# Attention scores as half-array products of all 128 tokens, and a reordered opening

## The chip, the cores and the metric

The kernel runs on one core of a Trainium2 chip. Time is the device time of one execution in microseconds (us), lower is better. TensorE (PE) multiplies, its weight loads are listed as an engine of their own (PEld); VectorE (DVE) reduces, transposes in blocks and adds; ScalarE (ACT) applies functions and copies out of the accumulator banks; GpSimd (POOL) does elementwise work; SyncE (SP) starts most of the transfers.

## The reference

Cross attention with a layer norm ahead of it, for 32 batches of 512 tokens of 512 features, and a context of 77 rows per batch; 16 heads of 64.

```python
xs = layernorm(state, ln_gamma, ln_beta)
xc = layernorm(context, ln_gamma, ln_beta)
q = split_heads(xs @ Wq + bq)
k = split_heads(xc @ Wk + bk)
v = split_heads(xc @ Wv + bv)
scores = jnp.einsum('bhqd,bhkd->bhqk', q, k) * scale
attn = jax.nn.softmax(scores, axis=-1)
o = jnp.einsum('bhqk,bhkd->bhqd', attn, v)
o = o.transpose(0, 2, 1, 3).reshape(B, S, N_HEADS * D_ATT)
out = o @ Wo + bo
return out + state
```

Everything is float32.

## The kernel before

There are two stages. The first (`project_context`, up to about 240 us of the span) normalises the context, projects all keys and values and writes them to memory. The second (`attend`) goes through the batches. Order is written out by hand, engine by engine; there is no scheduler. Batches 0 and 1 are written out as calls `batch(0, 0)` and `batch(1, 1)`, the other 30 run in a loop as `batch(b, 2)`; the second argument is `past`.

Projections are taken in three passes (lines 38 to 40): each operand is split into a high and a low part, and high x high, high x low and low x high are summed. One query projection `project_queries` is 4 x 3 products of 128x128 weights and 512 columns; an output unit of `output` is 3 such products. Queries of two heads at a time, a pair, come out as one tile of 128 rows (64 of the one head, 64 of the other) by 512 tokens. `PAIRS` is 8.

A batch has eight slots p = 0 to 7. In slot p TensorE projects the queries of pair p (those of pair 7 at the end of slot 6) and computes the scores of pair p - 1 (in slot 0: of pair 7 of the batch before). Slots 1 and 2 hold a value block each, `weigh_values`, in which the probabilities of four pairs of the batch before are multiplied with the values; the others hold output units of the batch before.

Scores have two forms. The full form, `scores` (line 1102), takes 128 rows: the queries of 128 tokens of both heads are the weights, and the keys `k_s` of the pair, 154 columns with zeros in the quarters that would mix the heads, move through. It is four products of two token tiles per bank, and after two of them the half is announced; it waits for the exponentials of the pair before half by half. The quarter form, `scores_by_head` (line 1085), uses tiles of 64 rows and 64 columns: 16 products of 77 columns, one bank per head, both banks being announced at the end. Its wait `scores_may_begin` asks for all exponentials of the pair before; it stands ahead of the last three products of the query projection in front. Products of float32 operands run as two passes each, so a profile shows twice as many records. `SPLIT_PAIRS` says for which pairs the quarter form is used: none in batch 0, pairs 0 to 3 in batch 1, 0 to 2 in the loop.

Per pair the other engines follow: VectorE takes the negated row maxima (`maxima`, line 892), ScalarE the exponentials with their sums (`exponentials`, line 1015, eight instructions), VectorE the reciprocals (line 909), GpSimd multiplies (`divide`, line 812), VectorE transposes the probabilities of the pair before (line 902). ScalarE also adds the bias to the queries (line 1002) and makes the high parts of the attention output, VectorE the low parts (`output_low`, line 916).

The x of the next batch is prepared on the side: statistics (lines 136 to 145, wait for the transfer of `x_in`), normalisation, transposition, scale and shift, rounding to the high part (line 173), low part (line 181). The second x (batch 1) goes through `second_x` on VectorE at the end of slots 0 to 6 of batch 0, and is transposed on TensorE behind the scores of slot 2; the third x is loaded once the second is split.

## Time and profile before

| | |
|---|---|
| median of 3 runs | 2106.62 us (2105.91 to 2108.54) |
| the profiled execution | 2108.45 us |
| its span, first to last instruction | 2106.1 us |
| mean granted clock of TensorE | 0.998 |
| TensorE busy | 2083.1 us, 99% |
| VectorE, ScalarE, GpSimd busy | 61%, 48%, 32% |

Busy is the time in which an engine has at least one instruction in work; products on TensorE overlap, so distances between starts say what one costs. A record of the timeline gives start and duration, the line of the program, what is written and read, the tile of the array (rows*columns of weights), the shapes and how many alike follow each other.

### The profile page before, as it was taken

The numbers are of one execution on the slowest core, as the hardware profiler recorded it, in microseconds if no ns is written. First come the engines' busy times: TensorE is split into PE (matmuls) and PEld (weight loads), VectorE is DVE, ScalarE is ACT, GpSimd is POOL, SyncE is SP. The second block draws the span as 40 slices with busy tenths as digits, with TensorE's granted clock in tenths as the row PEclk, the third lists the DMA queues.
The fourth block names the chain that finished last, engine by engine and source line by source line (L and its number), as shares of the span: only waits on it lengthen the run. The fifth ranks groups of instructions, "written<-read, shape, count | busy, mean of one in ns | idle before, by whom it ended". The sixth has DMA issues, their size and how long they took to land.

```text
span 2106.1 us, 63218 instructions
## 1 busy us (share of the span) xinstructions
PE 2083.1 (99%) x23822; PEld 1747.2 (83%) x23822; DVE 1281.8 (61%) x2730; ACT 1021.2 (48%) x4737; POOL 677.0 (32%) x793
## 2 busy tenths in 40 slices
PE   8999989999999999999999999999999999999999
PEld 7888868888888888888888888888888888888887
DVE  7333566666666666666666666666666666666643
ACT  3322255544555555555544555555555554555552
POOL 2000233333333333333333333333333333333331
PEclk9999999999999999999999999999999999999999
DMA  7342334343343444444343433443343343434421
GB/s 265 130 140 99 99 78 105 93 104 92 97 101 93 105 110 103 100 101 104 91 110 85 103 95 99 105 110 101 100 103 98 97 105 85 108 88 101 110 64 56
DMA packets 184723, 217.54 MB, mean 103 GB/s; under 512 B 51376, under 2 KB 113840, under 8 KB 184688
## 3 DMA queue, kind: packets, MB, share of 16 engines
q1 hardware_dynamic: 176144, 196.89, 36.6%
q10 hardware_dynamic: 8544, 20.19, 2.5%
q8 instruction: 22, 0.36, 0.1%
q14 instruction: 13, 0.11, 0.0%
HBM read 131.81 MB, written 53.74 MB: 88 GB/s over the span
## 4 chain that ended last, share of the span: by engine, by line
PE 97%; DVE 1%; ACT 1%; DMA 1%; issue 0%; SPq 0%; POOL 0%; ACTq 0%; DVEq 0%
PE bank L38 26%; PE bank L40 25%; PE bank L39 25%; PE bank L1115 9%; PE bank L1102 8%; PE bank L1085 3%; ACT prob L1015 1%; DMA x_in<-in_x 1%; PE bank L550 0%; DVE x_stats L136 0%; DVE o_s L173 0%; DVE x_s L181 0%; PE bank L1157 0%; PE bank L610 0%; DMA spare<-in_ctx 0%
## 5 line engine op out<-in xcount | busy, mean ns | idle before, releaser
L812 POOL TENSOR_TENSOR prob<-prob,recip 128x308 f32<-128x308 f32 x512 | 384.8, 762 | 1103.9 <-DVE recip L909 1103.9
L1015 ACT ACTIVATE prob<-bank,neg_max 128x77 f32<-128x77 f32 x2048 | 632.2, 335 | 209.1 <-DVE neg_max L892 209.0
L1002 ACT ACTIVATE q_s<-bank,bq_c 128x512 f32<-128x512 f32 x256 | 176.2, 688 | 686.0 <-PE bank L40 665.4
L1015 ACT ACTIVATION_READ_ACCUMULATOR prob<-bank,neg_max 128x1 f32 x2048 | 439.9, 215 | 0.0
L38 PE MATMUL bank<-wo_s,o_s 128*128 128x512 f32 x1024 | 421.5, 412 | 0.0
L892 DVE TENSOR_REDUCE neg_max<-bank 128x4 f32<-128x308 f32 x512 | 232.6, 475 | 288.3 <-PE bank L1102 258.9
L40 PE MATMUL bank<-wo_s,o_s 128*128 128x512 f32 x1024 | 400.2, 391 | 0.0
L39 PE MATMUL bank<-wo_s,o_s 128*128 128x512 f32 x1024 | 399.8, 390 | 0.0
L38 PE MATMUL bank<-x_s,wq_s 128*128 128x512 f32 x992 | 394.0, 397 | 3.8 <-ACT prob L1015 3.8
L40 PE MATMUL bank<-x_s,wq_s 128*128 128x512 f32 x992 | 386.4, 390 | 0.0
L39 PE MATMUL bank<-x_s,wq_s 128*128 128x512 f32 x992 | 386.3, 389 | 0.0
L902 DVE STREAM_TRANSPOSE pT_s<-prob 128x768 f32<-128x768 f32 x256 | 247.9, 968 | 0.6 <-POOL prob L812 0.6
L38 PEld LDWEIGHTS bank<-x_s,wq_s 128*128 128x128 f32 x992 | 186.1, 188 | 52.0 <-issue 15.3
L40 PEld LDWEIGHTS bank<-wo_s,o_s 128*128 128x128 f32 x1024 | 192.2, 188 | 43.7
L38 PEld LDWEIGHTS bank<-wo_s,o_s 128*128 128x128 f32 x1024 | 192.4, 188 | 37.4 <-issue 0.3
L39 PEld LDWEIGHTS bank<-wo_s,o_s 128*128 128x128 f32 x1024 | 192.7, 188 | 34.3
L40 PEld LDWEIGHTS bank<-x_s,wq_s 128*128 128x128 f32 x992 | 186.2, 188 | 39.9
L39 PEld LDWEIGHTS bank<-x_s,wq_s 128*128 128x128 f32 x992 | 186.3, 188 | 36.9
L909 DVE RECIPROCAL recip<-sums 128x4 f32<-128x4 f32 x512 | 84.0, 174 | 199.6 <-ACT prob L1015 186.0
L1102 PEld LDWEIGHTS bank<-k_s,q_s 128*128 128x128 f32 x1296 | 187.8, 189 | 19.4 <-issue 4.2
L1102 PE MATMUL bank<-k_s,q_s 128*128 128x154 f32 x1296 | 197.3, 294 | 4.4 <-ACT prob L1015 4.4
L1115 PE MATMUL bank<-pT_s,v_r 32*64 32x128 f32 x12288 | 193.8, 274 | 3.7 <-issue 2.8
(93 smaller groups left out, 2234.1 us busy)
## 6 DMA issues: line engine op xcount, KB each, us to landing
v_r<-v_scratch SPq DMA_DIRECT2D x128, 256.0 KB
x_bo<-in_x SPq DMA_DIRECT2D x32, 1024.0 KB, 5.8
out<-o_out SPq DMA_DIRECT2D x128, 256.0 KB, 2.1
x_in<-in_x SPq DMA_DIRECT2D x124, 256.0 KB, 4.1
x_n<-x_in SPq DMA_DIRECT2D x480, 64.0 KB, 2.0
k_in<-k_scratch SPq DMA_DIRECT2D x32, 308.0 KB, 3.2
v_scratch<-spare ACTq DMA_DIRECT2D x19, 512.0 KB, 3.1
k_scratch<-spare ACTq DMA_DIRECT2D x32, 256.0 KB, 2.0
```

Of the source, the lines that this page charges most:

```text
L38: nc.tensor.matmul(out, s_hi, m_hi, start=first, stop=False)
L39: nc.tensor.matmul(out, s_hi, m_lo, start=False, stop=False)
L40: return nc.tensor.matmul(out, s_lo, m_hi, start=False, stop=last)
L812: pool.tensor_tensor(pr, pr, rc[:, :, None].to_broadcast([P, 4, KEYS]), ALU.mult).then_inc(probs_ready, 1)
L892: nc.vector.tensor_reduce(neg_max[:, p % 2, :, h] if heads else neg_max[:, p % 2, 2 * h:2 * h + 2, :].rearrange("p t a -> p (t a)"), ps_s[ ...
L902: nc.vector.transpose(pT_s[:, p].rearrange("p t a k -> p (t a k)"), prob[:, p % 2].rearrange("p t a k -> p (t a k)")).then_inc(probs_trans ...
L909: nc.vector.reciprocal(recip[:, *part], sums[:, *part]).then_inc(recip_ready, 1)
L1002: nc.scalar.activation(q_s[:, p % 2, :].rearrange("d (t q i) -> d q t i", t=QT, q=QUADS), ps_proj[p % 2][:, :].rearrange("d (q t i) -> d q ...
L1015: last = nc.scalar.activation(prob[:, p % 2, t, a, 0:KEYS], ps_s[h][:, n * KEYS:(n + 1) * KEYS], ACT.Exp, bias=neg_max[:, p % 2, t, a:a + ...
L1085: mm = nc.tensor.matmul(ps_s[a][toks, t * KEYS:(t + 1) * KEYS], query_tile(p, t)[head, toks], k_s[head, p, cols], start=True, stop=True)
L1102: mm = nc.tensor.matmul(ps_s[h][:, (t % 2) * W2:(t % 2 + 1) * W2], query_tile(p, t), k_s[:, p, :], start=True, stop=True)
L1115: mm = nc.tensor.matmul(banks[q][a * DH:(a + 1) * DH, s * P:(s + 1) * P].rearrange("d (t i) -> d t i", t=QT), v_r[rows, j, p, a, :], pT_s[ ...
```

## The change

The parameter `parts` of `scores_by_head` says into how many parts the 128 tokens of a tile are cut. It was fixed at two (64 tokens); now it is one, 64 rows by 128 tokens, 8 products of 77 columns, except in slots 5 and 6 of batch 1. `SPLIT_PAIRS` becomes 8 for batch 1 and the loop, so all pairs there go by head, and the maxima, exponentials, reciprocals and divisions of these pairs take the layout by head. Where no query projection with the wait stands in front (slots 0 and 7), `scores_may_begin` is called on its own.

In batch 0 `second_x` moves from the end of the slot to just behind the maxima, its steps come one or two slots later, and the transpositions on TensorE follow the scores of slot 3. In batch 1 the statistics of the third x move from slot 0 to the end of slot 1, its first two normalisations to slot 2, and the queries of pair 3 are projected ahead of the second value block.

```diff
-        SPLIT_PAIRS = [0, 4, 3]
+        SPLIT_PAIRS = [0, 8, 8]
...
-                    divide(b - 1, 7, False)
+                    divide(b - 1, 7, by_head(past, 7))
...
-                    if p == 1 and not last:
+                    if p == 1 and past != 1 and not last:
                         x_inverse_deviation(pool, g, b + 1)
                     divide(b, p - 1, by_head(past, p - 1))
+                    if p == 1 and past == 1:
+                        x_inverse_deviation(pool, g, b + 1)
...
-                if p == 0:
+                if p == 1:
                     x_statistics(nc, dve, g, 1, range(QT))
                     x_aggregate(nc, dve, g, 1)
-                if p in (2, 3):
-                    shift_second_x(2 * p - 4)
-                    shift_second_x(2 * p - 3)
+                if p == 2:
+                    x_normalise(nc, dve, g, 1, range(QT))
                 if p == 4:
+                    for c in range(DC):
+                        shift_second_x(c)
+                if p == 5:
                     x_round(nc, dve, g, 1, range(DC))
-                if p in (5, 6):
-                    x_low(dve, g, 1, [2 * p - 10, 2 * p - 9], x_split_g if p == 5 else x_split_v)
+                if p in (6, 7):
+                    x_low(dve, g, 1, [2 * p - 12, 2 * p - 11], x_split_g if p == 6 else x_split_v)
...
                         maxima(*one, by_head(past, one[1]))
+                    if past == 0:
+                        second_x(p)
                     if two:
...
-                    if p == 1 and past == 0:
-                        x_normalise(nc, dve, g, 1, range(QT))
                     if one:
                         reciprocals(*one, by_head(past, one[1]))
-                    if p == 0 and past and not last:
+                    if p == 0 and past >= 2 and not last:
                         x_statistics(nc, dve, g, b + 1, range(QT))
...
-                    if p == 0 and past and not last:
+                    if p == 0 and past >= 2 and not last:
                         normalise_x(b + 1, range(0, 2))
                     if p in (1, 2) and past >= 1:
                         output_low(b - 1, p - 1)
+                    if p == 1 and past == 1:
+                        x_statistics(nc, dve, g, b + 1, range(QT))
+                        x_aggregate(nc, dve, g, b + 1)
+                    if p == 2 and past == 1:
+                        normalise_x(b + 1, range(0, 2))
...
-            def scores_by_head(p):
+            def scores_by_head(p, parts=1):
...
-                        for c in range(2):
-                            toks = slice(c * DH, (c + 1) * DH)
+                        for c in range(parts):
+                            toks = slice(c * P // parts, (c + 1) * P // parts)
...
-                    if p < 7 and not (past == 0 and p == 0):
+                    if p < 7 and not (past == 0 and p == 0) and not (past == 1 and p == 3):
                         project_queries(b, p, past == 0, one if one and by_head(past, one[1]) else None)
                     if one and by_head(past, one[1]):
-                        scores_by_head(one[1])
+                        if p in (0, PAIRS - 1):
+                            scores_may_begin(*one)
+                        scores_by_head(one[1], 2 if past == 1 and p in (5, 6) else 1)
                     elif one:
                         scores(*one, past == 0)
-                    if p == 2 and past == 0:
+                    if p == 3 and past == 0:
                         for c in range(DC):
                             transpose_second_x(c)
+                    if p == 2 and past == 1:
+                        project_queries(b, 3, False, (b, 2) if by_head(past, 2) else None)
                     if p in (1, 2) and past >= 1:
                         weigh_values(b - 1, p - 1, past == 1)
```

The lines of the program move by up to eleven: scores by head are on line 1091 afterwards, the full form on 1108, the value block on 1121, the maxima on 896.

TensorE in the loop, the scores of pair 7 in slot 0, between the last products of a projection and the first of the output; before:

```order
L40 MATMUL bank<-x_s,wq_s 128x512
L1093 ISA
L1101 ISA
L1102 MATMUL bank<-k_s,q_s 128x154 x4
L38 MATMUL bank<-wo_s,o_s 128x512
```

and after:

```order
L40 MATMUL bank<-x_s,wq_s 128x512
L1077 ISA
L1082 ISA
L1091 MATMUL bank<-k_s,q_s 128x77 x8
L38 MATMUL bank<-wo_s,o_s 128x512
```

Four products of 154 columns over all rows have become eight of 77 columns over half of them; the same happens in slots 4 to 7, and in slots 1 to 3 eight such products take the place of sixteen of 64x77.

TensorE in slots 2 and 3 of batch 1; `pT_s,v_r` is the value block, `wo_s,o_s` the output. Before:

```order
L1085 MATMUL bank<-k_s,q_s 64x77 x16
L1115 MATMUL bank<-pT_s,v_r 64x128 x96
L38 MATMUL bank<-x_s,wq_s 128x512
...
L40 MATMUL bank<-x_s,wq_s 128x512
L1085 MATMUL bank<-k_s,q_s 64x77 x16
L38 MATMUL bank<-wo_s,o_s 128x512
```

and after:

```order
L1091 MATMUL bank<-k_s,q_s 128x77 x8
L38 MATMUL bank<-x_s,wq_s 128x512
...
L40 MATMUL bank<-x_s,wq_s 128x512
L1121 MATMUL bank<-pT_s,v_r 64x128 x96
L1091 MATMUL bank<-k_s,q_s 128x77 x8
L38 MATMUL bank<-wo_s,o_s 128x512
```

The twelve products of the queries of pair 3 have gone ahead of the value block, and the scores of pair 2 follow it directly.

VectorE in slots 5 and 6 of batch 0, with the rounding and low parts of the second x (`o_s`/`x_s` of lines 173 and 181). Before, from the end of slot 4:

```order
L909 RECIPROCAL recip<-sums 128x4 x2
L173 CAST x_s<-x_in 128x512 x4
L892 TENSOR_REDUCE neg_max<-bank 128x4 x2
L902 STREAM_TRANSPOSE pT_s<-prob 128x768
L887 COPY k_s<-k_in 64x2x77 x2
L909 RECIPROCAL recip<-sums 128x4 x2
L181 TENSOR_TENSOR x_s<-x_in,x_s 128x512 x2
L892 TENSOR_REDUCE neg_max<-bank 128x4 x2
```

and after, from the start of slot 5:

```order
L896 TENSOR_REDUCE neg_max<-bank 128x4 x2
L173 CAST x_s<-x_in 128x512 x4
L906 STREAM_TRANSPOSE pT_s<-prob 128x768
L891 COPY k_s<-k_in 64x2x77 x2
L913 RECIPROCAL recip<-sums 128x4 x2
L896 TENSOR_REDUCE neg_max<-bank 128x4 x2
L181 TENSOR_TENSOR x_s<-x_in,x_s 128x512 x2
L906 STREAM_TRANSPOSE pT_s<-prob 128x768
```

The work for x stood between the reciprocals and the next maxima; it stands between the maxima and the transposition now.

## Rows read from the trace of the kernel before

**Rows 1.** The page, part 1: busy time, share of the span, instructions.
```profile
PE 2083.1 (99%) x23822; PEld 1747.2 (83%) x23822; DVE 1281.8 (61%) x2730; ACT 1021.2 (48%) x4737; POOL 677.0 (32%) x793
```

**Rows 2.** TensorE's waits up to 408 us: us, times, longest.
```profile
PE bank L1102 <- ACT prob L1015: 4.4, 9, 1.7
PE bank L38 <- ACT prob L1015: 3.8, 2, 3.4
```

**Rows 3.** Busy by stretch: us, PE, PEld, DVE, ACT, POOL, PEclk, DMA share, GB/s.
```profile
286.00:298.00 12.00, 7.69 (x246) 6.19 (x236) 9.68 (x24) 6.08 (x28) 2.60 (x4) 0.87 0.13 32
408.00:2040.00 1632.00, 1632.00 (x20470) 1370.20 (x20469) 1047.04 (x2256) 849.95 (x4091) 587.40 (x681) 1.00 0.40 100
```

**Rows 4.** Timeline of TensorE, full form: start, us, line, names, tile, shapes, count.
```profile
1003.44 0.39 PE L40 MATMUL bank<-x_s,wq_s 128*128 128x512 f32 x1
...
1004.12 0.39 PE L40 MATMUL bank<-x_s,wq_s 128*128 128x512 f32 x1
1004.35 1.21 PE L1102 MATMUL bank<-k_s,q_s 128*128 128x154 f32 x8
1005.29 0.50 PE L38 MATMUL bank<-wo_s,o_s 128*128 128x512 f32 x1
1005.62 0.39 PE L39 MATMUL bank<-wo_s,o_s 128*128 128x512 f32 x1
```

**Rows 5.** Timeline of TensorE, quarter form (pair 2).
```profile
1054.60 0.39 PE L40 MATMUL bank<-x_s,wq_s 128*128 128x512 f32 x1
1054.91 0.76 PE L1085 MATMUL bank<-k_s,q_s 64*64 64x77 f32 x32
1055.61 0.50 PE L38 MATMUL bank<-wo_s,o_s 128*128 128x512 f32 x1
1055.95 0.40 PE L39 MATMUL bank<-wo_s,o_s 128*128 128x512 f32 x1
```

**Rows 6.** Timeline of TensorE, a value block.
```profile
1049.06 2.98 PE L1115 MATMUL bank<-pT_s,v_r 32*64 32x128 f32 x192
```

**Rows 7.** Weight loads by line and form: count, busy us, mean ns, idle.
```profile
L1102 PEld LDWEIGHTS bank<-k_s,q_s 128*128 128x128 f32 x1296 | 187.8, 189 | 19.4 <-issue 4.2 <-ACT prob L1015 2.9
...
L1115 PEld LDWEIGHTS bank<-pT_s,v_r 32*64 32x64 f32 x12288 | 177.8, 131 | 10.4 <-issue 4.0 <-DVE o_s L916 1.2
L1085 PEld LDWEIGHTS bank<-k_s,q_s 64*64 64x64 f32 x3008 | 57.6, 133 | 33.3 <-issue 33.3
```

**Rows 8.** One line's products: ns min/median/max, first and last start, tile.
```profile
L1085 PE MATMUL bank<-k_s,q_s x3008: 223/227/332, 284.3 to 2034.0; 64*64 64x77 f32 x188
```

**Rows 9.** Timelines around pairs 5 and 6: scores of TensorE, exponentials of ScalarE.
```profile
1018.75 1.21 PE L1102 MATMUL bank<-k_s,q_s 128*128 128x154 f32 x8
...
1023.23 1.21 PE L1102 MATMUL bank<-k_s,q_s 128*128 128x154 f32 x8
...
1019.99 0.33 ACT L1015 ACTIVATE prob<-bank,neg_max 128x77 f32<-128x77 f32 x1 [0.27 <-DVE neg_max L892]
...
1022.10 0.36 ACT L1015 ACTIVATE prob<-bank,neg_max 128x77 f32<-128x77 f32 x1
```

**Rows 10.** Timeline of TensorE in batches 0 and 1; in brackets idle before, releaser.
```profile
264.24 0.68 PE L1102 MATMUL bank<-k_s,q_s 128*128 128x154 f32 x4
...
279.03 0.76 PE L1102 MATMUL bank<-k_s,q_s 128*128 128x154 f32 x4 [0.28 <-ACT prob L1015]
...
293.66 0.47 PE L38 MATMUL bank<-x_s,wq_s 128*128 128x512 f32 x1 [3.38 <-ACT prob L1015]
...
296.58 5.29 PE L1115 MATMUL bank<-pT_s,v_r 32*64 32x128 f32 x192 [0.93 <-DVE o_s L916]
```

**Rows 11.** Timeline of VectorE in batches 0 and 1.
```profile
265.28 1.91 DVE L173 CAST x_s<-x_in 128x512 fp32r<-128x512 f32 x4
...
285.12 2.47 DVE L136 BATCH_NORM_STATS2 x_stats<-x_in 128x6 f32<-128x512 f32 x4 [1.57 <-DMA x_in<-in_x]
...
294.04 2.48 DVE L916 TENSOR_TENSOR o_s<-bank,o_s 128x512 fp32r<-128x512 f32 x4 [0.31 <-ACT o_s L1025]
```

More of the change, by code:

```diff
@@ L835, in _ @@
             batch(B - 1, 2, True)
-            divide(B - 1, 7, False)
+            divide(B - 1, 7, by_head(2, 7))
             residual(B - 1, range(QT))
@@ L965, in batch @@
                         add_residual(b - 2, 3, False)
-                    if p == 0 and past and not last:
+                    if p == 0 and past >= 2 and not last:
                         normalise_x(b + 1, range(0, 2))
@@ L973, in batch @@
                         turn_x(b + 1)
-                    if past == 0:
-                        second_x(p)
                     if p == 6 and past and not last:
@@ L984, in _ @@
             add_residual(B - 2, 2, False)
-            maxima(B - 1, 7, False)
+            maxima(B - 1, 7, by_head(2, 7))
             transpose_probs(B - 1, 6, False)
-            reciprocals(B - 1, 7, False)
+            reciprocals(B - 1, 7, by_head(2, 7))
             add_residual(B - 2, 3, False)
@@ L1045, in _ @@
                 batch(b, 2)
-            exponentials(B - 1, 7, False, False)
+            exponentials(B - 1, 7, False, by_head(2, 7))
             output_high(B - 1, 0, ps_end)
@@ L1185, in _ @@
                 batch(b, 2)
-            scores(B - 1, 7, False)
+            scores_may_begin(B - 1, 7)
+            scores_by_head(7)
             output(B - 2, OUT_UNITS[0])
```

## The prediction

> **What bounds the kernel now.** I read the page's busy times first, then TensorE's waits, then its timeline. TensorE is busy for 99% of the span [rows 1]. The reader should distrust that figure, since overlapping products count as busy, and so look at the waits: up to 408 us TensorE lost 4.4 + 3.8 us to ScalarE's exponentials [rows 2] (the other waits of that stretch are in the context phase or under 1.5 us), and from 408 to 2040 us it is busy in every one of 1632 us, at full clock [rows 3]; the list of waits is empty for that stretch. So from the second pass of the loop on, TensorE's own instruction stream is the time, each microsecond taken from it or added to it counts thirty times, and VectorE, ScalarE, GpSimd and the DMAs have slack. The opening, batches 0 and 1, is the one place where waits can be saved.
>
> **The price of the two forms of scores today.** Ordinary products of 512 columns follow each other every (1004.12 - 1003.44)/3 = 0.227 us [rows 4]. With the full form (four products of 128 rows, each run as two passes, so 8 records) the start of the last product before the scores and the start of the second one after it are 1005.62 - 1004.12 = 1.50 us apart; two ordinary steps off, one pair of heads costs **1.05 us**. The quarter form (16 products of 64x64, 32 records) gives 1055.95 - 1054.60 = 1.35, less 0.45: **0.90 us** [rows 5]. The second number has parts, and the new form needs them one by one. The scores start 1054.91 - 1054.60 - 0.227 = 0.08 us late: the array runs empty where the tile size changes. The block lasts 0.76 us from first start to last end, and one record lasts 0.227 us (the median) [rows 5, 8], so the last starts 0.53 us after the first. Then comes the array time of the last, another 0.1 us of emptying, and the next product of 512 takes 0.50 instead of 0.39 us [rows 5]: its 128 columns of weights, normally loaded under the product before, are loaded in the open, **0.11 us**. The records of weight loads say the same: 189 ns for 128 columns, 133 for 64, so 56 ns for 64 columns [rows 7]. They also say that rows don't matter: 32 rows and 64 columns take 131. In the quarter form the first load costs 0.05 us, and the other (0.53 - 0.05) = 0.48 us are 7 steps of 0.069 us, in each of which all four tiles do one product. A load of 64 columns (0.056) fits under that step, so the products set it.
>
> **The new form.** 8 products of 64 rows by 128 tokens by 77 keys, 16 records, two row tiles side by side, so 8 steps as before. Moving columns and steps are those of the quarter form; but each step now has a load of 128 columns per tile, 0.11 us by the rows above, and I take it that a tile can do no more than its next load while its present product runs. The step is the longer of 0.069 and 0.11: the loads set it. The new form costs 0.90 + 0.055 (first load twice as wide) + 7 x (0.110 - 0.069) = **1.24 us**: 0.20 more than the full form, 0.345 more than the quarter form. That no row shows this tile is the main uncertainty. Bounds from rows: below, 8 steps of 0.069 with nothing run empty, 0.55 us; above, the loads of the two row halves one after the other, 16 steps of 0.11, 2.1 us. I take the load-bound step because the loads of the value block (32 rows, 64 columns) overlap across tiles (192 of them in 2.98 us is 0.0155 each [rows 6], far under 0.056), which speaks against the upper end, while every change of tile size in rows 4 to 6 shows the array emptied, against the lower.
> The Trainium skill, page "TensorE: Matmul & The Clock Gate", section "LDWEIGHTS (loading the stationary operand)", says that a load takes its columns over 1.2 GHz and that rows don't matter, 32x128 like 128x128. That is 107 ns, an estimate from the page; the trace agrees with 0.11, and the sum by the page's figure would be some 5 us lower.
>
> **Per batch of the loop.** Before, pairs 0 to 2 have the quarter form and 3 to 7 the full one. After, all eight have the new form: 3 x 0.345 + 5 x 0.197 = 2.02 us. Pairs 0 and 1 stand ahead of a value block, where the array is emptied anyway, but that holds for quarter and new form alike, so their difference is the same. 30 batches: **+60.6 us**. Batches 0 and 1 change too: four pairs from quarter to new (+1.38), two from full to quarter (pairs 4 and 5 of batch 1, -0.30), two from full to new (+0.39), and pair 7 of batch 0 (+0.20): **+1.7 us**.
>
> **Waits in the loop.** By head, TensorE may begin a pair only when all exponentials of the pair before are done, not half of them. The shortest pitch is between pairs 5 and 6: scores start at 1018.75 and 1023.23, and the last exponential begins at 1022.10 and ends at 1022.46 [rows 9]: 0.8 us to spare. VectorE's maxima, GpSimd's division and ScalarE's exponentials begin that much later in each pair, which nobody waits for. The new form lengthens the chain by about 0.35 us and the pitch by 0.2: covered. Pair 7 gets such a wait too, but follows pair 6 at more than twice this pitch. The divisions of GpSimd and the maxima have the same sizes in either layout: nothing. SP's instructions stand as before.
>
> **Batch 0.** Two scores that nothing disturbs are 12 x 0.227 + 1.05 = 3.8 us apart; from 264.24 to 279.03 [rows 10] three slots took 14.8, 4.9 each. Why: VectorE does its work for the second x after the reciprocals, when ScalarE has finished, and the next maxima queue behind it, as with the rounding of 1.91 us at 265.28 [rows 11]. Now that work stands ahead of the transposition, while ScalarE runs its eight exponentials (1019.99 to 1022.46, 2.5 us, in a quiet slot [rows 9]), and is hidden by them: -3.4 us for three slots. The statistics, which wait for x_in, move behind the first maxima, which frees the 1.7 us wait of pair 1 and some of the next: -2. The turn into batch 1 (exponentials late for the last products of its first query) gives -1. Sum -6.4. What would be late next is the matmul stream itself, 3.8 us a slot, and a few tenths where all four shifts fall in one slot.
>
> **Batch 1.** VectorE waits for the third x until 285.12 and does its statistics ahead of the maxima of pair 0 [rows 11], which costs TensorE 3.4 us at 293.66, then 0.9; the clock falls to its lower level (mean 0.87 over 286 to 298 [rows 3]) and a value block takes 5.29 instead of 2.98 us [rows 6, 10]. Now the first value block runs without it, but the statistics (2.47 us) and the aggregation stand behind the low parts of the output (2.48 us [rows 11]), ahead of the maxima of pair 1. I put TensorE's wait at the last three products of query 3, which are ahead of the second value block: scores of pair 1 end about 2 us before VectorE reaches their maxima, then 2.5 us of exponentials: 3 us idle. Behind that the second low parts (2.5 us) and now four normalisations, which I count at about as much, hold up the maxima of pair 2: about 1.8 us more. Against 4.3 of waiting and 2.3 of slow clock now, I take -2.5 us; bounds 0 and -6.6. The two batches together: **-8.9 us**, bounds 0 and -14.
>
> **Sum.** 60.6 + 1.7 - 8.9 = +53.4 us. The profiled run took 2108.45 us with a span of 2106.1; the median of the three timed runs is 2106.62, half a microsecond from the span. I add to the median: **2160 us**. With a load of 0.105 to 0.115 us (+-8 us) and the bounds of the opening this case spans 2147 to 2176.
>
> **Rivals.**
> *Products set the step* (0.069 us as in the quarter form, loads hidden). The new form would cost 0.90 + 0.055 = 0.95: -0.10 for each full pair, +0.05 for each quarter one, -0.35 a batch, -10.5 in 30, and -9 in the opening: 2087. This is the rival on the other side; it decides if a load of 128 columns in a half array needs under 0.069 us. For it: 32 loads of the quarter form fit in 0.53 us. Against it: those have 64 columns each. The same page of the Trainium skill, "Measured speedup vs the span model", counts packed products as one duration and about 4 ns for each further tile, with no term for loads; by that rule it would come out this way.
> *No emptying between 128 and 64 rows with all 128 columns in use.* Then loads at both ends are hidden: 8 x 0.11 = 0.88, which is -0.17 for five full pairs, -0.02 for pair 2, and about +0.18 for the two ahead of a value block (where the quarter form adds only 0.70, since 0.1 of emptying and 0.1 of load are paid there anyway): -0.5 a batch, about 2082. With a step of 0.069 as well, 0.55 a pair, -3 a batch: some 2003.
> *Loads of the two halves one after the other*: 2.1 us a pair, 5 x 1.07 + 3 x 1.22 = 9.0 a batch, +270: about 2370.
> *The rearranged opening alone tells*, the forms being equal: 2098.
>
> **How the numbers follow.** Load-bound step, as forecast: 0.67. Product-bound: 0.15. No emptying: 0.08, with the faster step 0.03. Halves in turn: 0.04. Forms equal: 0.03. A measurement of this kernel tells about 0.2%, 4 us, from no change. Faster is 0.28, within 0.2% 0.01, slower 0.71. The forecast's own range, 2147 to 2176, holds some 0.6; to leave out no more than 2 in 10 it must reach to the product-bound case: 2080 to 2178.
>
> **What will show it.** Weight loads of the new scores: 189 ns each, 16 a pair, and steps between groups of two records of 0.11 us (right) or 0.07 (wrong). The start-to-start distance over a pair with two ordinary steps off: 1.24, not 0.95 or 0.88. A loop pass of 59.6 us instead of 57.6, with no TensorE waits in it. Pitch of scores in batch 0 near 3.8 us; a wait of about 3 us ahead of the last products of query 3 of batch 1. Wrong would be a pass under 57.6, or waits at pair 6 for the exponentials.

## The result, and the profile after

The changed kernel takes **2162.1 us** (median of 4 runs, 2161.3 to 2162.82), the kernel before beside it 2106.33 (4 runs, 2105.91 to 2108.54): a ratio of 1.0263, 95% interval 1.0247 to 1.028, or +55.8 us. Forecast were +53.4. The profiled execution took 2161.66 us with a span of 2159.8. That of before lies 2.1 us above its median, so the spans differ by 53.7 us, two less than the medians; distances inside a trace are free of this.

Page of the kernel after, part 1 (beside [rows 1]):

```profile
PE 2139.4 (99%) x23590; PEld 1752.5 (81%) x23590; DVE 1270.2 (59%) x2730; ACT 1023.6 (47%) x4737; POOL 677.4 (31%) x793
```

TensorE grew by 56.3 us of busy time with 232 records fewer; VectorE, ScalarE and GpSimd stayed within 12 us of what they were. The windows view (columns as in [rows 3]) says that it is TensorE's stream again:

```profile
286.00:298.00 12.00, 8.63 (x238) 7.04 (x237) 6.28 (x18) 5.08 (x22) 5.08 (x6) 1.00 0.09 27
408.00:2040.00 1632.00, 1632.00 (x19323) 1333.33 (x19322) 1006.20 (x2188) 821.65 (x3947) 569.93 (x660) 1.00 0.39 97
```

From 408 to 2040 us TensorE is busy in every microsecond, as before, at full clock. In 286 to 298 us the granted clock is 1.00 where it was 0.87 [rows 3]. Now one pair in the new form, TensorE's timeline of after (to be read as [rows 4, 5]):

```profile
417.18 0.39 PE L40 MATMUL bank<-x_s,wq_s 128*128 128x512 f32 x1
417.50 1.12 PE L1091 MATMUL bank<-k_s,q_s 64*128 64x77 f32 x16
418.55 0.50 PE L38 MATMUL bank<-wo_s,o_s 128*128 128x512 f32 x1
418.88 0.39 PE L39 MATMUL bank<-wo_s,o_s 128*128 128x512 f32 x1
```

418.88 - 417.18 - 0.454 = **1.246 us** a pair; forecast 1.24. The block lasts 1.12 us; less one record of 0.279 that leaves 0.84 for the distance of the first start from the last. The starts of the single records in the trace (medians over 146 pairs from 500 to 1600 us) say how it divides: they come two by two, 0.007 us apart, one for each row half, with a first step of 0.171 us and six of 0.11. The first step is 0.06 longer than the others. The records by form, products first, then loads (count, busy us, mean ns, idle before):

```profile
L1091 PE MATMUL bank<-k_s,q_s 64*128 64x77 f32 x3952 | 276.5, 279 | 0.0
```
```profile
L1091 PEld LDWEIGHTS bank<-k_s,q_s 64*128 64x128 f32 x3952 | 239.7, 187 | 86.9 <-issue 86.9
```

A load of 128 columns is recorded with 187 ns in a half array too (full array 189 [rows 7]). The pass of the loop, from one first value block of a batch to the next, in after:

```profile
1000.47 2.98 PE L1121 MATMUL bank<-pT_s,v_r 32*64 32x128 f32 x192
...
1060.04 2.98 PE L1121 MATMUL bank<-pT_s,v_r 32*64 32x128 f32 x192
```

59.57 us. In before such a block starts at 991.50 and the next at 1049.06 [rows 6]:

```profile
991.50 2.98 PE L1115 MATMUL bank<-pT_s,v_r 32*64 32x128 f32 x192
```

57.56 us, so +2.01 a pass (forecast +2.02). The same block marks out where the difference of the spans arises: in batch 2 it starts at 343.80 after and 349.78 before, in batch 31 at 2072.79 and 2021.02.

```profile
343.80 2.98 PE L1121 MATMUL bank<-pT_s,v_r 32*64 32x128 f32 x192
...
2072.79 2.98 PE L1121 MATMUL bank<-pT_s,v_r 32*64 32x128 f32 x192
```
```profile
349.78 2.98 PE L1115 MATMUL bank<-pT_s,v_r 32*64 32x128 f32 x192
...
2021.02 2.98 PE L1115 MATMUL bank<-pT_s,v_r 32*64 32x128 f32 x192
```

So -5.98 us up to the loop's first block, +57.75 in 29 passes (29 x 2.01 = 58.3), +1.9 behind it: +53.7.

The opening, TensorE in batch 1 of after (in brackets idle before and releaser):

```profile
279.92 2.98 PE L1121 MATMUL bank<-pT_s,v_r 32*64 32x128 f32 x192
...
292.18 0.47 PE L38 MATMUL bank<-x_s,wq_s 128*128 128x512 f32 x1 [3.01 <-ACT prob L1021]
...
293.05 2.98 PE L1121 MATMUL bank<-pT_s,v_r 32*64 32x128 f32 x192
...
304.19 0.47 PE L38 MATMUL bank<-x_s,wq_s 128*128 128x512 f32 x1 [1.02 <-ACT prob L1021]
```

The 3.01 us stand ahead of the last products of query 3, where the prediction put 3 us, and a second wait of 1.02 follows a slot later. The second value block takes 2.98 us, not 5.29 [rows 10]. VectorE (its timeline, after) shows both moves: the rounding of the second x stands behind the maxima, and the statistics of the third x end just before the maxima for which the 3.01 us wait:

```profile
262.31 0.83 DVE L896 TENSOR_REDUCE neg_max<-bank 128x4 f32<-128x308 f32 x2
263.06 1.93 DVE L173 CAST x_s<-x_in 128x512 fp32r<-128x512 f32 x4
...
286.08 2.46 DVE L136 BATCH_NORM_STATS2 x_stats<-x_in 128x6 f32<-128x512 f32 x4
288.94 0.83 DVE L896 TENSOR_REDUCE neg_max<-bank 128x4 f32<-128x308 f32 x2
```

### The profile page after: what moved, and what is told of

Same layout as the page of the kernel before. It is cut to its first block, busy times and chain, and to the rows that moved or that the text cites. A ratio compares the mean times of both kernels' runs of the same rounds, so it can differ in the third digit from the quotient of the medians.

```text
span 2159.8 us, 62754 instructions
## 1 busy us (share of the span) xinstructions
PE 2139.4 (99%) x23590; PEld 1752.5 (81%) x23590; DVE 1270.2 (59%) x2730; ACT 1023.6 (47%) x4737; POOL 677.4 (31%) x793
## 4 chain that ended last, share of the span: by engine, by line
PE 87%; DVE 1%; ACT 1%; issue 0%; ACTq 0%; DVEq 0%
PE bank L38 24%; PE bank L40 21%; PE bank L39 21%; PE bank L1091 12%; PE bank L1121 9%; ACT prob L1021 1%; DVE x_stats L136 0%; DVE o_s L920 0%; DVE neg_max L896 0%; PE bank L1108 0%; DVE x_in L865 0%; DVE x_n L846 0%; DVE pT_s L906 0%; PE bank L1163 0%; DVE x_s L173 0%
## 5 line engine op out<-in xcount | busy, mean ns | idle before, releaser
L896 DVE TENSOR_REDUCE neg_max<-bank 128x4 f32<-128x308 f32 x512 | 220.5, 471 | 383.3 <-PE bank L1091 380.7
L1091 PEld LDWEIGHTS bank<-k_s,q_s 64*128 64x128 f32 (+1 forms) x4016 | 241.0, 186 | 87.6 <-issue 87.6
L1091 PE MATMUL bank<-k_s,q_s 64*128 64x77 f32 (+1 forms) x4016 | 278.1, 279 | 0.0
```

The costliest lines, as they stand in the source:

```text
L896: nc.vector.tensor_reduce(neg_max[:, p % 2, :, h] if heads else neg_max[:, p % 2, 2 * h:2 * h + 2, :].rearrange("p t a -> p (t a)"), ps_s[ ...
L1091: mm = nc.tensor.matmul(ps_s[a][toks, t * KEYS:(t + 1) * KEYS], query_tile(p, t)[head, toks], k_s[head, p, cols], start=True, stop=True)
```

## The experiments

Each time is the median of the executions whose number is given; where none is given, it is a single execution, and executions of one kernel differ by up to 4.8 us. Two questions. First, what sets the 1.24 us: **loads** of 128 columns (the theory), the **products** themselves, or the layout by head with its waits. Second, what the **opening** gives, and whether it adds to the forms.

### The two halves of the change

`e1_opening_only`: the changed kernel, with before's forms.

```diff
-        SPLIT_PAIRS = [0, 8, 8]
+        SPLIT_PAIRS = [0, 4, 3]
...
-                        scores_by_head(one[1], 2 if past == 1 and p in (5, 6) else 1)
+                        scores_by_head(one[1], 2)
```

> The reordered opening alone, with the forms of scores of the kernel before (quarter form for pairs 0 to 3 of batch 1 and 0 to 2 of the loop, full form elsewhere). My theory: the opening is worth 9 us and independent of the forms, so about 2097 us; one pass of the loop stays 57.56 us. Rival, the gain of the opening hangs on the new form: 2106 us.

2102.03 us (10 runs; before beside it 2106.41 in 16), ratio 0.9981 (0.9972 to 0.9991): -4.4 us, half of the -8.9 forecast. The pass is 57.56, as it had to be. Its first block of batch 2 starts at 342.44, 7.3 us earlier than in before's trace. The traces flatter the edit: the profiled execution of before took 2.0 us more than its median here, that of e1 1.0 us less, and the two spans differ by 6.9 us. There is also a kind of wait that the prediction had no term for, "issue" (columns: total, times, longest):

```profile
PE bank L1121 <- issue: 2.4, 2, 1.3
PE bank L1091 <- issue: 2.2, 2, 1.3
```

4.6 us of it here, 1.3 of them in batch 1 at 297.16; before has 2.8 and after 2.7.

`e2_forms_only`: before, with the new form and nothing rearranged.

```diff
-        SPLIT_PAIRS = [0, 4, 3]
+        SPLIT_PAIRS = [0, 8, 8]
...
-                        for c in range(2):
+                        for c in range(parts):
...
+                        if p in (0, PAIRS - 1):
+                            scores_may_begin(*one)
+                        scores_by_head(one[1], 2 if past == 1 and p in (5, 6) else 1)
```

> The new form for all pairs of batch 1 and the loop (quarter form in slots 5 and 6 of batch 1), with the opening of the kernel before. My theory: 2.01 us more in each of 30 passes and 1.7 in batches 0 and 1: about 2168 us, pass 59.57 us. Rival, the reordered opening costs something that the form is blamed for: below 2160 us.

2165.85 us (4 runs), ratio 1.0279 (1.0261 to 1.0296): +59.4, with a pass of 59.59. The forms are the whole loss. The loop alone should give 30 x 2.03 = 61, so by the medians the two opening batches gave back 1.5 instead of costing 1.7. The trace shows a shorter wait there (TensorE, then VectorE, of `e2_forms_only`):

```profile
291.42 0.47 PE L38 MATMUL bank<-x_s,wq_s 128*128 128x512 f32 x1 [1.01 <-ACT prob L1015]
```
```profile
282.90 2.44 DVE L136 BATCH_NORM_STATS2 x_stats<-x_in 128x6 f32<-128x512 f32 x4
```

The statistics of the third x begin at 282.90 and wait for nothing; in before they waited for the transfer until 285.12 [rows 11], and the wait of 3.38 [rows 10] has become 1.01. It would be natural to put this down to the new forms, but the traces do not allow it. The windows of 250 to 254 us, before, then `e2_forms_only` (seventh number: the granted clock):

```profile
250.00:254.00 4.00, 4.00 (x21) 3.98 (x22) 2.89 (x9) 2.91 (x17) 2.45 (x4) 0.57 0.66 90
250.00:254.00 4.00, 4.00 (x29) 3.65 (x29) 2.81 (x9) 2.82 (x17) 2.54 (x4) 1.00 0.72 102
```

Up to here both kernels run the same code. In before's profiled execution the clock was at its lower level for 3.4 us, which cost 1.7, and everything behind came later by that much: SyncE issued the transfer of the third x at 277.10, in e2 at 275.36. So 1.7 of the 2.2 us by which the statistics begin earlier are a difference of two executions. In all, the clock was low for 10.2 us of the opening in before's trace and for 3.4 in e2's, and half of the difference, 3.4 us, is as much as the 3.4 by which e2's loop begins earlier (its first block starts at 346.36). That the forms shorten the wait is therefore not shown. By the medians the rearrangement gives 2165.85 - 2162.1 = 3.75 us on top of the new forms and 4.4 alone; within what executions differ by, that is the same.

### What sets the step

`e5_cols128` and `e6_cols154`: the same loads, more moving columns. The scores of the second head are then taken over overlapping columns and are not those of the reference.

```diff
+    WIDE = 128
...
-                            mm = nc.tensor.matmul(ps_s[a][toks, t * KEYS:(t + 1) * KEYS], query_tile(p, t)[head, toks],
-                                                  k_s[head, p, cols], start=True, stop=True)
+                            mm = nc.tensor.matmul(ps_s[a][toks, t * KEYS:t * KEYS + WIDE], query_tile(p, t)[head, toks],
+                                                  k_s[head, p, a * (W2 - WIDE):a * (W2 - WIDE) + WIDE], start=True, stop=True)
```

> The kernel after, each product of scores by head streaming 128 columns of keys instead of 77; what is too much is overwritten by the next tile. The second head gets a window of columns that is not its own, so its scores are not those of the reference; the work is the same otherwise. My theory, loads of 128 columns set the step of 0.11 us: 128 columns take 0.108 us (as in the value block) and are still hidden, so 2162 us as before. Rival, products set the step: 0.04 us more in each of 8 steps, 0.32 a pair, +77 us, 2240 us.

2175.32 us. TensorE's timeline of `e5_cols128`:

```profile
1041.96 0.39 PE L40 MATMUL bank<-x_s,wq_s 128*128 128x512 f32 x1
1042.28 1.16 PE L1092 MATMUL bank<-k_s,q_s 64*128 64x128 f32 x16
...
1043.71 0.39 PE L39 MATMUL bank<-wo_s,o_s 128*128 128x512 f32 x1
```

A pair costs 1043.71 - 1041.96 - 0.454 = 1.296 us, 0.05 above the 1.246 of 77 columns. If columns set the step, two thirds more of them would have lengthened all of the steps (the rival's 2240 us). The steps did not move: the starts of the records are 0.213 us apart in the first step and 0.112 in the other six, against 0.171 and 0.111 in after. So nearly all of the 0.05 lies in the first step of the block, which does grow with the columns; the expectation had no term for it, and 8 x 0.05 x 30 is the 12 us, of 13, by which it missed.

`e6_cols154` (the same edit with `WIDE = 154`):

> As the run with 128 columns, but 154 columns (the second head's scores are not those of the reference). A product of 154 columns takes 0.131 us in the full form. My theory: now the products set the step, 0.131 instead of 0.1115, 0.16 us a pair, +38 us, about 2200 us. Rival, loads and products of a tile do not overlap at all but add up: 0.107 + 0.131 a step, over 2350 us.

2217.28 us.

```profile
1043.59 0.39 PE L40 MATMUL bank<-x_s,wq_s 128*128 128x512 f32 x1
1043.91 1.32 PE L1092 MATMUL bank<-k_s,q_s 64*128 64x154 f32 x16
...
1045.49 0.39 PE L39 MATMUL bank<-wo_s,o_s 128*128 128x512 f32 x1
```

1.446 us a pair, +0.20: now the columns do count. By the starts of the records 0.06 of it is the first step again (0.235), and the other six take 0.131 instead of 0.111, which makes 0.12. So the step is the longer of load and product, and the crossing lies between 128 and 154 columns; 77 is well on the side of the loads. The first step, forgotten again, is 0.06 x 240 = 15 of the 17 us of the miss.

`e7_all_rows`: the same eight loads of 128 columns and 77 moving columns, but over all 128 rows, so that two products can no longer run side by side.

```diff
-                                                  k_s[head, p, cols], start=True, stop=True)
+                                                  k_s[:, p, cols], start=True, stop=True)
```

(and `query_tile(p, t)[:, toks]` for the other operand).

> The kernel after, but each product of scores by head uses all 128 rows (the rows of the other head meet zeros), so the result is the same, there is no change of the tile size and no two tiles side by side: 16 records of 77 columns one after the other. My theory: a load of 128 columns sets the step of each, 16 x 0.11 = 1.76 us a pair against 1.24, +0.52 x 240 = +125 us, about 2287 us. Rival, products of 77 columns set it: 16 x 0.067 = 1.07 us, about 2121 us.

2306.24 us, pass 64.24.

```profile
1045.85 0.39 PE L40 MATMUL bank<-x_s,wq_s 128*128 128x512 f32 x1
1046.08 1.90 PE L1091 MATMUL bank<-k_s,q_s 128*128 128x77 f32 x16
...
1048.09 0.39 PE L39 MATMUL bank<-wo_s,o_s 128*128 128x512 f32 x1
```

The block is 1.90 us; less 0.27 for one record, over 15 steps, 0.109 each. Eight steps of 0.11 became sixteen: in the new form the loads of the two row halves do overlap. The run also shows what the change of tile size costs: the first score starts 0.23 us after the product before it, at ordinary pitch, where the new form starts after 0.32. The Trainium skill says the same in "TensorEngine Tiling (Array Packing)", section "Key Properties": tiles load weights and multiply in parallel, and a change of the tiling mode empties the array; the blocks of 1.90 and 1.12 us put 0.78 us on the first, the two starts 0.09 us on the second.

`e8_head_after_head`: the new form with its loops exchanged, four products of one head, then four of the other.

```diff
-                for t in range(QT):
-                    for a in range(2):
+                for a in range(2):
+                    for t in range(QT):
```

> The kernel after, with the eight products of a pair in another order: the four of the first head, then the four of the second, instead of the heads in turn. My theory: two tiles run side by side only where their products alternate in the program; now 16 steps of 0.11 us follow each other, about 2.1 us a pair instead of 1.24, +0.88 x 238 = +210 us, about 2372 us. Rival, each tile has a queue of its own and the order doesn't matter: 2162 us.

2292.55 us, a miss by 80 against the expectation of no overlap.

```profile
1000.29 0.39 PE L40 MATMUL bank<-x_s,wq_s 128*128 128x512 f32 x1
1000.61 1.62 PE L1091 MATMUL bank<-k_s,q_s 64*128 64x77 f32 x16
...
1002.50 0.40 PE L39 MATMUL bank<-wo_s,o_s 128*128 128x512 f32 x1
```

1.756 us a pair: 0.51 more than alternating heads, not 0.88. The block less one record, 1.34 us, is 12 steps of 0.11 and not 15, so the second head begins when the first is about half through. The starts of the records say the same: up to 0.506 us there are five, one at a time, then two series of 0.11 us run side by side. Some records are started ahead of their turn, but not eight. Alternating is worth 0.51 x 8 x 30 = 122 us, of the 130 by which this run is longer than the changed kernel.

### Better forms, and a wait that was not expected

The quarter form is the cheapest per pair, so the question was whether it beats both kernels everywhere.

`e3_quarter_all_but_6`: quarter form for all pairs of batch 1 and the loop except pair 6, which keeps the full one.

```diff
-        SPLIT_PAIRS = [0, 8, 8]
+        SPLIT_PAIRS = [(), (0, 1, 2, 3, 4, 5, 7), (0, 1, 2, 3, 4, 5, 7)]
...
-                        if p in (0, PAIRS - 1):
-                            scores_may_begin(*one)
-                        scores_by_head(one[1], 2 if past == 1 and p in (5, 6) else 1)
+                        scores_by_head(one[1], 2)
```

(Two things not printed above: the wait ahead of pair 7 stands before the last three products of the first query projection, and the last pair of the last batch has the quarter form too.)

> The kernel after, but by head in the quarter form (64 tokens at a time) for pairs 0 to 5 and 7, and in the full form for pair 6; the wait ahead of pair 7 stands before the last three products of the first query projection. My theory: the slowdown is the width of the weight loads, not the layout by head nor its waits; pairs 3, 4, 5 and 7 cost 0.90 instead of 1.05 us, so -0.15 x 4 x 30 = -18 us and -9 for the opening: about 2079 us, pass 56.96 us. Rival, going by head in more pairs makes TensorE wait or lose time whatever the tile: above 2110 us.

2101.03 us (7 runs), ratio 0.9972 (0.9961 to 0.9984): faster than before, but 22 us above the 2079 expected. The pass is 57.07, so 0.49 a pass came of the 0.60; with the -4.4 of the opening that would still be 2106.4 - 4.4 - 14.7 = 2087.3. The rest is outside of the passes. The waits and, from 346 to 354 us, the chain that ended last, of `e3_quarter_all_but_6`:

```profile
PE bank L1123 <- issue: 11.1, 4, 4.6
```
```profile
346.72 2.10 PE bank L1123 x127
348.83 4.10 issue
352.92 1.61 PE bank L1123 x61
```

In the middle of a value block of the loop's first pass TensorE stands for 4.1 us with nothing to wait for that the profile shows but its next instruction. What was moved meanwhile (DMA queues, 348.6 to 352.9 us) has this row beside the keys' transfer:

```profile
q8 instruction: 1, 0.02, 1.4%
```

One fetch of instructions, 0.02 MB. And with the two long waits the clock fell to its lower level of 1.2 GHz for a while (windows; seventh number is the granted clock):

```profile
354.00:358.00 4.00, 4.00 (x29) 2.99 (x16) 2.48 (x4) 2.06 (x4) 0.00 (x0) 0.63 0.01 4
2069.00:2073.00 4.00, 4.00 (x34) 2.99 (x19) 0.00 (x0) 0.00 (x0) 4.00 (x4) 0.50 0.01 4
```

The trace of `e1_opening_only`, which has the same opening, is the one to set beside this: both span 2099.2 us, so all of the 14.7 us of 30 passes are gone. Waits of 11.1 instead of 4.6 are 6.5 of it. The clock was low for 6.8 us from 292.1 (behind a wait for exponentials), 3.4 from 353.5 and 6.8 from 2067.0, and nowhere in e1's opening or loop; half of these 17.0 us is 8.5. Together 15.0. A new theory came of it: the quarter form puts 32 records into a pair, the new form 16 and the full one 8; straight stretches of many short products run through TensorE's code faster than it is delivered, where it has not yet been run.

`e4_new_3_to_7`: the changed kernel, quarter form again for pairs 0 to 2 in the loop.

```diff
-                        scores_by_head(one[1], 2 if past == 1 and p in (5, 6) else 1)
+                        scores_by_head(one[1], 2 if p in (1, 2, 3) or past == 1 and p in (5, 6) else 1)
```

> The kernel after, with the quarter form for pairs 0 to 2 again and the new form for pairs 3 to 7. My theory: each of 3 x 31 pairs gets back 0.345 us: 2162 - 32 = 2130 us, pass 58.54 us. Rival, the loss sits in the pairs that came from the full form (their waits for all exponentials): the time stays near 2150 us or above.

2139.56 us (before beside it 2108.29). The pass, 58.56, is as expected: three pairs gave 1.02, 0.34 each, which confirms 1.246 against 0.90. The 10 us missing have the signs of e3: waits named issue of 9.0 us in all (7.1 at the value block, 1.9 at other lines), and a low clock for 10.2 us (TensorE's waits, then its timeline):

```profile
PE bank L1121 <- issue: 7.1, 3, 4.1
```
```profile
350.34 1.12 PE L1121 MATMUL bank<-pT_s,v_r 32*64 32x128 f32 x22 [4.08 <-issue]
...
351.98 0.63 PE L39 MATMUL bank<-x_s,wq_s 128*128 128x512 f32 x1
```

Products of 512 columns take 0.63 instead of 0.39 us behind the wait: the lower clock.

`e9_quarter_late_wait`: e3, and in batch 1 the wait for the exponentials of pair 1 stands behind the second value block, not ahead of the last products of query 3.

```diff
+                        if past == 1 and p == 3:
+                            scores_may_begin(*one)
                         scores_by_head(one[1], 2)
...
-                        project_queries(b, 3, False, (b, 2) if by_head(past, 2) else None)
+                        project_queries(b, 3, False)
```

> The same, and in batch 1 the wait for the exponentials of pair 1 stands behind the second value block instead of ahead of the last three products of query 3. My theory: the 3.4 us gap there is filled by the value block, about 2.7 us less than the kernel with the early wait: 2076 us. Rival, the value block waits for VectorE too and the gap only moves: the same time as the other.

2096.6 us (4 runs), ratio 0.9952 (0.9936 to 0.9969): -4.4 against e3, more than the 2.7 expected. The value block now runs inside the wait, and the waits for exponentials fell from 5.5 to 2.2 us; the clock, which fell at 292 us in e3, held there.

`e10_new_in_batch1`: e9, with the new form instead of the quarter form in batch 1 alone. It makes that batch's products slower and its code shorter.

```diff
-                        scores_by_head(one[1], 2)
+                        scores_by_head(one[1], 1 if past == 1 and p not in (5, 6) else 2)
```

> The run with quarter form and late wait, but batch 1 has the new form (half as many instructions a pair) except in its slots 5 and 6, as in the kernel after. By the widths of the loads alone: 5 pairs x 0.345 = +1.7 us, 2098 us. If TensorE's waits named issue (4.3 us at the first value block of the loop, 1.3 before) come from code that isn't there yet, fewer instructions ahead of the loop move or shorten them: 2093 to 2097 us. One pass of the loop stays 57.07 us in both.

**2084.86 us** (4 runs, 2083.51 to 2086.16; before beside it 2106.04), ratio 0.9899 (0.9882 to 0.9915): 1.0% below before, and faster by 8 us than the best that was expected. The loop is untouched (pass 57.07), but most of the waiting is gone (waits, first of `e9_quarter_late_wait`, then of `e10_new_in_batch1`):

```profile
PE bank L1123 <- issue: 11.0, 5, 4.1
PE bank L1123 <- issue: 3.0, 2, 1.7
```

11.0 us became 3.0, at the loop's end too, where nothing was edited, and the mean clock is 0.999. The shorter code also moves all code behind it, so this run does not tell the amount of code from its place.

`e11_code_shifted`: e9, with 32 more idle products at the very start. No batch's work or code is shorter; all later code lies further on.

```diff
-        WARM = 14
+        WARM = 46
```

> The run with quarter form and late wait, with 32 more products of the identity at the very start (46 instead of 14), which changes nothing but the place of all later TensorE code in its blocks and costs 3 to 5 us once at the start. If the waits named issue hang on where the blocks of code end, those of 4.3 us at the first value block of the loop and of 4.2 us at the last ones change by more than 0.5 us, while one pass stays 57.07 us. Rival, they hang on something in the data (probabilities, values): unchanged.

2090.56 us: 6 us faster than e9, although the first scores start 3.5 us later.

```profile
PE bank L1123 <- issue: 5.5, 4, 1.7
```

11.0 us became 5.5 by a shift alone, though the shift moves the times behind it too, by 3.5 us. The fetches settle what the waits are. In the 13 traces of this case TensorE has 38 waits named issue from 240 us on, of 0.4 to 4.7 us, and each ends 1.1 to 1.6 us behind the end of a fetch of 16 KB on queue q8; in the trace of e3 the fetch runs from 350.49 to 351.44 and the wait ends at 352.92. In the 33 waits of up to 1.8 us the fetch had begun at least 0.4 us before TensorE stopped. In the five of 3.9 to 4.7 us (two each in e3 and e9, one in e4) it began only 1.6 to 2.4 us after. Between 400 and 2030 us, in the repeated passes, no trace has a fetch and none has such a wait. So these waits are waits for code, and do not come from the arithmetic of the forms. Why a fetch begins late in one place and in time in another is not shown.

## Why the prediction was right

**The new form.** 1.24 forecast, 1.246 measured, and the parts of the working held: loads of 128 columns at about 0.11 us a step in either half (e5: more columns leave the step alone), halves side by side (e7: without them 0.109 x 16), 8 steps. The bounds, 0.55 and 2.1, were both far off, and the weight of the value block's row against the upper end was well placed. e7 and e8 came at 1.79 and 1.76.

**The loop.** +2.02 a pass forecast, +2.01 measured; no TensorE wait in the loop's steady passes. The pitch between pairs 5 and 6 held. Scores of TensorE and the last exponential of ScalarE in after (beside [rows 9]):

```profile
1040.11 1.12 PE L1091 MATMUL bank<-k_s,q_s 64*128 64x77 f32 x16
```
```profile
1039.21 0.36 ACT L1021 ACTIVATE prob<-bank,neg_max 128x77 f32<-128x77 f32 x1
```

The exponential ends at 1039.57, 0.54 us before these scores; 0.8 before less 0.15 was the forecast's reckoning.

**The rivals.** Product-bound (2087): refuted by e5, whose steps did not move with the columns. The rule of the Trainium skill beside it ("TensorE: Matmul & The Clock Gate", section "Measured speedup vs the span model"), which counts packed products without their loads, does not hold for this kernel: 0.11 us a step against 0.07. No emptying (2082): refuted by the open load and the gap that after still shows at both ends (0.32 ahead, 0.50 behind). Halves in turn (2370): refuted by e7, where they do go in turn and which costs 144 us more. Equal forms (2098): refuted by e2.

**The opening** was the term that failed in size: -8.9 forecast for the rearrangement, -4.4 measured alone (e1) and -3.75 on top of the new forms. Where it fell short can be read by the parts of its sum, in the traces of before and e1; the fall of the clock at 250 us is taken off, 1.7 us of before that the prediction did not see.

Batch 0, -6.4 forecast: the first value block starts at 279.17 in e1 and 285.04 in before, which is 5.9 earlier and 4.2 without that fall. Moving the statistics gave 1.8 of the 2 forecast. The three slots behind pair 4, forecast to give 3.4 at a pitch of 3.8 us each, gave 1.9: the first took 3.8, the other two 4.5 and 4.6, with waits of 0.37 us for exponentials and 0.19 for the second x left in them. The turn into batch 1 gave 0.4 of 1. That the work for x would be hidden behind the exponentials in every slot is the step that failed. After shows the same; TensorE's scores of pairs 3, 4 and 7:

```profile
256.78 1.21 PE L1108 MATMUL bank<-k_s,q_s 128*128 128x154 f32 x8
260.60 1.21 PE L1108 MATMUL bank<-k_s,q_s 128*128 128x154 f32 x8
...
273.58 1.12 PE L1091 MATMUL bank<-k_s,q_s 64*128 64x77 f32 x16
```

3.8 us for the slot behind pair 3, but 13.0 for the three behind pair 4, where before took 14.8 [rows 10].

Batch 1, -2.5 forecast: from its first value block to that of batch 2 are 64.7 us in before and 63.3 in e1, -1.5. The waits did not shrink, as forecast: 4.3 us in before, 4.7 in e1 (3.33 for exponentials, 1.34 for code). What was gained is the clock, and that is not gained in each execution: of e1's ten, five with a mean granted clock of 0.999 or more took 2100.9 to 2101.5 us, five with 0.998 took 2102.6 to 2104.2. In after the 3.01 us wait was there, the one behind it was 1.02, not 1.8.

**The forms in the opening** failed the other way, +1.7 forecast, about -1.5 measured: 62.3 for all new forms, 59.4 by e2. The cause stays open, since the traces differ there by the clock as much as by the forms. The two misses, 5.2 us (-3.75 for -8.9) and 2.9 us (59.4 for 62.3), had opposite signs; that the sum came nearer (53.4 against 55.8) than its larger part is luck.

**What stays open.** Executions of before differ by up to 4.8 us (2104.03 to 2108.8 in 16), and a profile is one of them, so splits of the opening finer than 2 us are readings of two traces and not settled. Nor are the 0.1 us a pass by which e3 fell short, or what decides when a fetch of code begins.

## What to carry to other kernels

When half-array products are small, price their weight loads first: a load costs by its weight columns whatever the rows, a step lasts as long as the longer of load and product, and the row halves overlap fully only when they alternate. A cheaper form in a loop can be paid for outside of it: after each such edit read the "issue" waits of the loop's first pass and of the code behind it, and try the shorter-coded form where code runs once. Here that, with quarter forms in the loop and the rearranged opening, gives the version that beats both kernels, 2084.86 us.

## What the runs showed that was not expected

TensorE can stand 4.1 us for want of its own instructions (e3, e4), with one fetch of 0.02 MB beginning only after it has stopped, and its clock then goes to 1.2 GHz (0.50 to 0.63 granted in the windows above) for some microseconds, although the engine is busy again. Kernels with the same loop had 11.0, 5.5 or 3.0 us of such waits depending on what stood ahead of the loop (e9, e11, e10).

The clock also falls in one execution and not in another at the same place of the same code (250.4 us, before and e2), and what it costs there, 1.7 us, is more than a third of the 4.4 us that the rearranged opening was worth.

Head after head still overlapped in part (1.756 us, where alternating takes 1.246 and no overlap at all 1.786 over full rows, the latter without a change of tile size).
